# Sparse cross-attention and a mixture of experts in one loop: new places for the same pieces of work on four engines

## The chip, the cores and the metric

One core of one Trainium2 chip runs the whole kernel. The metric is the device time of one execution in microseconds (us). The kernel is written against the engines directly: every engine has its own list of instructions, and semaphores order them.

## The reference

The input is `x` of 16 batches with 256 tokens of 256 features, and a context of 77 tokens for each batch. All is fp32.

```
x   = x + Wo(attn(q = Wq·ln(x) + bq, k = Wk·ctx + bk, v = Wv·ctx + bv)) + bo
      attn = sparsemax(q·k / 4) · v             16 heads of 16 features
      sparsemax(s) = max(s - tau, 0), with tau so that each row sums to 1
out = x + moe(ln(x))
      logits = gate·ln(x);  top 2 of 8 by logits + lb_bias
      weights = sigmoid of the two, divided by their sum
      moe = sum over chosen experts of weight · W2(relu(W1·ln x)^2), plus one shared expert of weight 1
```

## The kernel before

**Tiles.** A batch is two tiles (t = 0, 1) of 128 tokens, one token on each partition. The scores S of a tile are 128 x 16 heads x 77 keys. The sparsemax threshold tau of each row comes from a guess out of the eight largest scores and four Newton rounds. All eight experts are computed for all tokens; the weights of the experts that were not chosen are 0. The shared expert is piece 0, the eight others are pieces 1 to 8.

**One batch's way through the engines.** These are the pieces (functions) that the lists below name, with their lines.

- `new_stats` (VectorE), `new_rstd` (GpSimd, L318), `new_norm` (ScalarE, L552), `new_turned`, `new_queries`, `new_scores` (TensorE and ScalarE, L1052 and L594): layer norm, queries, scores. `new_keys` (GpSimd, L326) makes the block-diagonal keys `k_diag` that the scores need.
- `new_tau` (VectorE, L1621): the eight largest of each row, 16 instructions a tile.
- `subtract` (GpSimd, L350, by the helper of L346): round r, tile t: over = S - tau. In round 0 five small instructions ahead of it make the guess for tau. Rounds 1 to 3 wait for VectorE's new tau.
- `sign_or_relu` (ScalarE, L610 and L612): the signs of `over` in rounds 0 to 2, its relu in round 3.
- `round_sum` (VectorE, L1632), `round_fold` (L1646), `round_count` (L1652), `round_lean` (L1641), `round_step` (L1658 to L1668): the sum of |over| of a tile, the count of positive entries by folding the signs, `lean` from tau and the key sums, and the step, whose last instruction writes tau. `last_sum`, `last_step` do round 3.
- `mid_subtract` (GpSimd), `mid_attention` (ScalarE): the attention itself. `mid_magnitude` (VectorE, L1689), `mid_tolerance` (GpSimd), `mid_tolerance_sum`, `mid_verdict` (VectorE, L1703), `late_unsettled` (TensorE, L1077), `late_verdict` (VectorE, L1709: it reads the count from PSUM), `late_settle` (VectorE, L1717: it loads the count into a register and branches): the check that all rows have converged. Only behind it may TensorE read the attention.
- `late_pieces` (TensorE, L1091): ten transposes of the attention for each tile; `late_heads` (L1103): attention times values; `late_output` (L1121): the output product Wo.
- `new_residual` (GpSimd, L341): xb = x + bo. `late_residual` (VectorE, L1757): x1 = output product + xb. `late_stats`, `late_rstd`, `late_norm`, `late_turned`, `late_route`, `late_sigmoids`, `late_gate`, `late_pick`, `late_weights`, `late_weight_roots`, `late_roots`: the second layer norm and the weights of the experts, spread over the engines.
- `layer1` (TensorE, L1151), `old_shared` (ScalarE) or `old_gates` (VectorE, L1799), `old_square` (ScalarE, L670), `layer2` (TensorE, L1164): the nine pieces of the feed-forward. `old_finish` (VectorE, L1807): the last sum, y.

**The order.** Each engine executes its list in order. `turn(b, ...)` is one turn of it: a batch b in its first Newton rounds, b-1 in its last ones and then in its output product, b-2 and b-3 in the feed-forward. The lists of the turns up to 6 are written out by hand in `fill`; from turn 7 on the function `turn` is used. The waits stand inside the pieces, so that they go with a piece wherever it is put. Three of them matter in the text:

```python
# layer1(f, p, i, c), TensorE: piece i may overwrite h_ps once piece i-2 has been gated
pe.wait_ge(gated.sem, gated.at(f, i - 1))
# late_residual(m, p), VectorE, for each tile t
dve.wait_ge(wo_done.sem, wo_done.at(m, t + 1))
# load_x(b, p), SyncE
sp.wait_ge(xn_ready.sem, xn_ready.at(b - 2))
sp.wait_ge(xb_ready.sem, xb_ready.at(b - 2))
```

**The queue of SyncE.** Its turn b issues, in this order: on even turns 25 small copies of values (`place_values`), the load of x for batch b+2 (`load_x`, L251), the store and the spreading of the experts' weights of batch b-1 (`spread_weights`, L255 and L260), and the output of batch b-2 (`store`, L266). It is not changed. The bias `bo` is loaded at the start from ScalarE's queue (L543).

## Time and profile before

| | |
|---|---|
| median of 3 runs | 810.07 us (806.54, 810.07, 810.37) |
| span of the profiled execution | 806.7 us, which is also taken as its own time |
| TensorE (PE) | 748.7 us busy, 93% |
| VectorE (DVE) | 629.3 us, 78% |
| GpSimd (POOL) | 524.8 us, 65% |
| ScalarE (ACT) | 464.8 us, 58% |
| DMA | 34.81 MB, mean 43 GB/s |

The runs give one time each; the span of the profiled execution lies at the low end of them. In the profile a row of a timeline has the start in us from the beginning of the span, the duration, the engine, the line of the kernel, the operation with its tiles, the number of instructions that were merged into the row, and in brackets how long the engine had been idle before and for whom it waited. PE is TensorE's matrix product; one fp32 matmul of the program is two such instructions.

### The profile page before, as it was taken

How to read it: one execution, taken by the hardware profiler on the slowest of the kernel's cores; microseconds unless marked ns; L12 is line 12 of the kernel's file. 1: busy time of each engine (PE TensorE's matmuls, PEld its weight loads, DVE VectorE, ACT ScalarE, POOL GpSimd, SP SyncE). 2: the span in 40 equal slices, each digit the busy share in tenths (PEclk: the TensorE clock that was granted, in tenths of full speed). 3: DMA queues.
4: the chain of work that ended last, by engine and by line, in shares of the span. 5: the costliest groups of instructions: out<-in, count | busy, mean ns of one | idle time of the engine just before them, and what ended most of it. 6: DMA issues, size and time to landing. Idle time of an engine off the chain costs nothing.

```text
span 806.7 us, 14068 instructions
## 1 busy us (share of the span) xinstructions
PE 748.7 (93%) x4512; PEld 612.7 (76%) x4512; DVE 629.3 (78%) x1827; ACT 464.8 (58%) x778; POOL 524.8 (65%) x585
## 2 busy tenths in 40 slices
PE   5457798899999999999999999999999999999998
PEld 4345676677887878788787878888887878787887
DVE  2877688698979889798979798897989797883221
ACT  3455475566657575666666575766666665655221
POOL 1767676767767767867687677768676777673100
PEclk9888998999999999999999999999999999999999
DMA  9310020101020001201020100201020101101010
GB/s 272 119 21 14 1 61 15 67 14 55 17 56 30 30 37 20 68 27 53 18 71 14 66 15 9 67 28 53 19 70 27 54 16 20 42 14 66 2 66 13
DMA packets 41050, 34.81 MB, mean 43 GB/s; under 512 B 23409, under 2 KB 38926, under 8 KB 38926
## 3 DMA queue, kind: packets, MB, share of 16 engines
q1 hardware_dynamic: 39713, 33.45, 13.7%
q10 hardware_dynamic: 1261, 0.44, 0.3%
q8 instruction: 36, 0.59, 0.3%
q14 instruction: 40, 0.33, 0.1%
HBM read 28.30 MB, written 4.33 MB: 40 GB/s over the span
## 4 chain that ended last, share of the span: by engine, by line
DVE 43%; POOL 23%; issue 16%; PE 14%; ACT 3%; DVEq 1%; DMA 0%; POOLq 0%; ACTq 0%
POOL over L346 15%; DVE fsum L1632 9%; DVE top L1625 7%; PE y_ps L1164 6%; DVE fold_a L1646 5%; PE h_ps L1151 5%; DVE g L1799 3%; POOL roots L414 3%; POOL attn L346 2%; DVE lean L1641 2%; DVE fsum L1672 2%; ACT over L612 2%; DVE fold_b L1652 1%; DVE unsettled L1703 1%; DVE f_stats L1597 1%
## 5 line engine op out<-in xcount | busy, mean ns | idle before, releaser
L346 POOL TENSOR_TENSOR over<-S,tau 128x1232 f32<-128x1232 f32 x128 | 286.8, 2256 | 109.1 <-DVE tau L1668 106.3
L1164 PE MATMUL y_ps<-w_sb,hid 128*128 128x256 f32 x1152 | 284.7, 383 | 3.6 <-ACT hid L670 2.7
L1151 PE MATMUL h_ps<-x1nT,w_sb 128*128 128x256 f32 x1152 | 286.9, 386 | 0.3 <-DVE g L1799 0.3
L1164 PEld LDWEIGHTS y_ps<-w_sb,hid 128*128 128x128 f32 x1152 | 212.8, 191 | 37.9 <-issue 7.7
L1151 PEld LDWEIGHTS h_ps<-x1nT,w_sb 128*128 128x128 f32 x1152 | 214.0, 192 | 30.4 <-issue 2.6
L610 ACT ACTIVATE signs<-over 128x1232 bf16<-128x1232 f32 x96 | 118.2, 1233 | 71.7 <-POOL over L346 71.1
L1799 DVE SCALAR_TENSOR_TENSOR g<-h_ps,sw_all 128x512 f32<-128x512 f32 x128 | 86.5, 684 | 78.9 <-ACT hid L670 44.2
L1632 DVE TENSOR_REDUCE fsum<-over 128x16 f32<-128x1232 f32 x96 | 137.2, 1429 | 13.7 <-POOL over L346 11.2
L670 ACT ACTIVATE hid<-g 128x512 f32<-128x512 f32 x144 | 89.5, 624 | 83.1 <-PE y_ps L1164 56.0
L346 POOL TENSOR_TENSOR attn<-S,tau 128x1232 f32<-128x1232 f32 x32 | 71.4, 2252 | 42.8 <-DVE tau L1679 42.8
L1625 DVE MAX8 top<-S 128x8 f32<-128x77 f32 x512 | 74.5, 221 | 6.7 <-ACT S L600 6.7
L1672 DVE TENSOR_REDUCE fsum<-over 128x16 f32<-128x1232 f32 x32 | 45.8, 1435 | 36.0 <-ACT over L612 36.0
L1646 DVE TENSOR_TENSOR fold_a<-signs 128x640 bf16<-128x640 bf16 x96 | 53.6, 571 | 2.5 <-ACT signs L610 2.5
L625 ACT ACTIVATE attnT<-s_ps 128x512 f32<-128x512 f32 x64 | 37.8, 593 | 30.4 <-PE s_ps L1091 29.6
L1091 PE MATMUL s_ps<-ident,attn 128*128 128x128 f32 x320 | 44.5, 278 | 8.6 <-DVEq L1717 8.1
L1091 PEld LDWEIGHTS s_ps<-ident,attn 128*128 128x128 f32 x320 | 36.3, 139 | 18.3 <-DVEq L1717 14.2
L612 ACT ACTIVATE over<-over 128x1232 f32<-128x1232 f32 x32 | 39.1, 1229 | 10.7 <-POOL over L346 10.7
L617 ACT ACTIVATE attn<-attn 128x1232 f32<-128x1232 f32 x32 | 39.1, 1230 | 5.6 <-POOL attn L346 5.4
L598 ACT ACTIVATE S<-s_ps 128x936 f32<-128x936 f32 x32 | 30.4, 950 | 19.3 <-PE m_ps L1064 19.3
L1658 DVE TENSOR_REDUCE den<-fold_b 128x32 f32<-128x640 bf16 x48 | 39.3, 818 | 1.2
L1103 PE MATMUL m_ps<-attnT,v_block 128*32 128x256 f32 (+1 forms) x544 | 38.4, 384 | 0.1
L414 POOL TENSOR_TENSOR roots<-roots,exponents 128x6 f32<-128x6 f32 x16 | 25.8, 1613 | 13.4 <-DVE roots L1789 13.4
(106 smaller groups left out, 922.8 us busy)
## 6 DMA issues: line engine op xcount, KB each, us to landing
sw_all<-sw_scratch SPq DMA_DIRECT2D x16, 1024.0 KB, 4.7
x_sb<-in_x SPq DMA_DIRECT2D x16, 256.0 KB, 2.8
w_sb<-in_w SPq DMA_DIRECT2D x2, 2048.0 KB, 12.7
out_y<-wk_sb SPq DMA_DIRECT2D x16, 256.0 KB, 2.1
sw_all<-in_ctx SPq DMA_DIRECT2D x1, 1078.0 KB
v_block<-v_all SPq DMA_DIRECT2D x56, 9.6 KB
wk_sb<-in_wk SPq DMA_DIRECT2D x1, 256.0 KB, 4.4
wq_sb<-in_wq SPq DMA_DIRECT2D x1, 256.0 KB, 4.4
```

The lines of the kernel that those rows point to most:

```text
L346: return pool.tensor_tensor(dst, S[:, p, t, :, 0:NK], tau[:, p, t].rearrange("p (h o) -> p h o", o=1).broadcast_to([P, NH, NK]), ALU.subtract)
L610: act.activation(signs[:, p, t, :, 0:NK], over[:, p, t], ACT.Sign).then_inc(sign_done[p].sem, 1)
L612: act.activation(over[:, p, t], over[:, p, t], ACT.Relu).then_inc(relu_done[p].sem, 1)
L670: act.activation(hid[:, i % 2], g[:, i % 2], ACT.Square).then_inc(hid_ready.sem, 1)
L1091: last = pe.transpose(s_ps[0:rows, i, c % 4 * P:(c % 4 + 1) * P], flat[:, c * P:c * P + rows], ident[:])
L1151: last = pe.matmul(h_ps[:, i % 2, c, :], w1_sb[:, e, k, c * P:(c + 1) * P], x1nT[:, p, k, :], start=(k == 0), stop=(k == KC - 1))
L1164: last = pe.matmul(y_ps[:, t, :], hid[:, i % 2, c, t * P:(t + 1) * P], w2_sb[:, e, c, :], start=(i == 0 and t == 0 and c == 0), stop=(i == ...
L1625: last = dve.max(top8[:, t, h], S[:, p, t, h, 0:NK])
L1632: dve.tensor_reduce(fsum[:, p, t * NH:(t + 1) * NH], over[:, p, t], AX.X, ALU.add, apply_absolute_value=True).then_inc(f_summed[p].sem, 1)
L1646: dve.tensor_tensor(fold_a[:, p, t], signs[:, p, t, :, 0:SW // 2], signs[:, p, t, :, SW // 2:], ALU.add).then_inc(signs_folded[p].sem, 1)
L1672: dve.tensor_reduce(fsum[:, p, t * NH:(t + 1) * NH], over[:, p, t], AX.X, ALU.add).then_inc(f_summed[p].sem, 1)
L1799: dve.scalar_tensor_tensor(g[:, i % 2], h_ps[:, i % 2], 0.0, sw_all[:, p, e:e + 1, :].broadcast_to([P, KC, TOK]), ALU.max, ALU.mult).then_ ...
```

## The change

No instruction is added or removed, no wait is changed and no tile: pieces of work change places in the lists of TensorE, VectorE, ScalarE and GpSimd. In the first turns nearly every turn has another order; then the function `turn` of each engine. SyncE's list is as before.

The function `turn`, GpSimd:

```diff
             def turn(b, p, q, ahead, new, mid, late, old, aged):
-                if old:
-                    new_residual(b - 3, q)
                 if aged:
                     late_rstd(b - 4)
...
                 if old:
                     subtract(b - 3, q, 3, 0)
                     subtract(b - 3, q, 3, 1)
+                    new_residual(b - 3, q)
                 if late:
                     new_keys(b - 2)
```

The function `turn`, VectorE:

```diff
                 if mid:
+                    round_lean(b - 1, q, 2)
                     round_sum(b - 1, q, 2, 0)
...
+                if late:
+                    late_weights(b - 2)
+                if mid:
                     round_fold(b - 1, q, 2, 1)
-                if late:
-                    late_weights(b - 2)
-                if mid:
-                    round_lean(b - 1, q, 2)
                     round_count(b - 1, q, 2)
...
                     last_step(b - 1, q)
+                    mid_magnitude(b - 1, q)
                 if ahead:
                     new_stats(b + 1, q)
-                if mid:
-                    mid_magnitude(b - 1, q)
                 if new:
                     new_tau(b, p, 0)
                     new_tau(b, p, 1)
                 if late:
                     old_gates(b - 2, p, 1)
+                if old:
+                    old_finish(b - 3, q)
                 if mid:
                     mid_tolerance_sum(b - 1)
                     mid_verdict(b - 1)
+                if late:
+                    old_gates(b - 2, p, 2)
+                if mid:
+                    late_verdict(b - 1)
+                    late_settle(b - 1, q)
                 if new:
                     round_sum(b, p, 0, 0)
-                if mid:
-                    late_verdict(b - 1)
-                    late_settle(b - 1, q)
-                if late:
-                    old_gates(b - 2, p, 2)
-                if new:
+                    round_sum(b, p, 0, 1)
                     round_fold(b, p, 0, 0)
-                    round_sum(b, p, 0, 1)
                     round_fold(b, p, 0, 1)
+                    round_lean(b, p, 0)
                     round_count(b, p, 0)
-                    round_lean(b, p, 0)
                     round_step(b, p, 0)
-                if old:
-                    old_finish(b - 3, q)
+                    round_lean(b, p, 1)
                 if late:
                     old_gates(b - 2, p, 3)
-                if new:
-                    round_lean(b, p, 1)
-                    round_sum(b, p, 1, 0)
                 if mid:
                     late_residual(b - 1, q)
                     late_stats(b - 1, q)
                 if new:
+                    round_sum(b, p, 1, 0)
+                    round_sum(b, p, 1, 1)
                     round_fold(b, p, 1, 0)
                     round_fold(b, p, 1, 1)
-                    round_sum(b, p, 1, 1)
```

The next turn of VectorE begins as before: `round_count` and `round_step` of round 1, the gates of pieces 4 and 5, `late_gate`.

In the function `turn` of ScalarE, `new_norm(b + 1)` goes from ahead of `late_heads` to behind `late_norm`, the squares of pieces 0 and 1 go to an earlier place, the square of piece 7 goes ahead of `new_turned(b, 1)`, and the sign of round 0, tile 1, goes behind the first tile's transposes. In that of TensorE, layer 1 of piece 0 goes ahead of `new_queries` with its first half, the transposes of a tile stand together, layer 2 of pieces 0 to 2 stands together behind the output product, and layers 1 and 2 of pieces 6, 7 and 3, 4 alternate.

In the first turns, from `fill`, GpSimd (the first lines), ScalarE (around the relu of batch 0) and TensorE (the output product of batch 1):

```diff
             def fill():
                 new_rstd(0)
+                new_residual(0, 0)
                 new_keys(0)
-                new_keys(1)
+                new_residual(1, 1)
+                new_rstd(1)
                 subtract(0, 0, 0, 0)
                 subtract(0, 0, 0, 1)
+                new_keys(1)
...
                 subtract(1, 1, 0, 1)
-                new_residual(1, 1)
+                new_rstd(2)
                 subtract(1, 1, 1, 0)
                 subtract(1, 1, 1, 1)
-                new_keys(2)
                 subtract(1, 1, 2, 0)
                 late_rstd(0)
-                new_rstd(2)
                 subtract(1, 1, 2, 1)
+                new_residual(2, 0)
+                new_keys(2)
...
                 sign_or_relu(0, 0, 2, 0)
+                pair_context(5)
                 sign_or_relu(0, 0, 2, 1)
-                new_queries(1)
                 new_scores(1, 1, 0)
-                pair_context(5)
                 sign_or_relu(0, 0, 3, 0)
+                pair_keys(5)
+                new_scores(1, 1, 1)
                 sign_or_relu(0, 0, 3, 1)
-                new_scores(1, 1, 1)
...
                 late_pieces(1, 0, 0)
                 late_pieces(1, 0, 1)
+                layer1(0, 0, 5, 1)
                 late_pieces(1, 0, 2)
+                layer1(0, 0, 6, 0)
                 late_pieces(1, 1, 0)
-                layer2(0, 3, 0)
+                late_pieces(1, 1, 1)
+                layer1(0, 0, 6, 1)
                 layer2(0, 3, 1)
-                late_pieces(1, 1, 1)
                 late_pieces(1, 1, 2)
                 late_heads(1)
+                layer1(0, 0, 7, 0)
                 late_output(1, 0)
                 late_output(1, 1)
```

In the first turns of VectorE, `round_lean` of rounds 1 and 2 and `mid_magnitude` go behind the step before them in most turns, and `key_sums` and `old_finish` change places. `late_residual` and `late_stats` stand ahead of both sums of round 1 in turns 4 and 5.

## Rows read from the trace of the kernel before

**Rows 1.** The page: the span, and part 1 for TensorE (busy, share, instructions).

```profile
span 806.7 us, 14068 instructions
...
PE 748.7 (93%) x4512; PEld 612.7 (76%) x4512; DVE 629.3 (78%) x1827; ACT 464.8 (58%) x778; POOL 524.8 (65%) x585
```

**Rows 2.** Windows: one steady turn; busy time and count of each engine, clock, DMA.

```profile
288.01:332.67 44.66, 44.07 (x282) 36.35 (x276) 38.88 (x115) 28.51 (x48) 32.81 (x37) 1.00 0.15 40
```

**Rows 3.** Timeline of TensorE, one steady turn: start, us, line, operation, count, idle before.

```profile
295.38 0.24 PE L1077 MATMUL s_ps<-ones,unsettled 128*1 128x1 f32 x4
...
297.28 1.09 PE L1091 MATMUL s_ps<-ident,attn 128*128 128x128 f32 x8 [0.51 <-DVEq L1717]
...
304.65 1.89 PE L1121 MATMUL m_ps<-wo_sb,OT 128*128 128x256 f32 x8
...
313.98 2.84 PE L1151 MATMUL h_ps<-x1nT,w_sb 128*128 128x256 f32 x12
```

**Rows 4.** Timeline of VectorE, the same turn.

```profile
293.97 0.75 DVE L1703 SCALAR_TENSOR_TENSOR unsettled<-asum,tol_sum 128x2 f32<-128x2 f32 x1
...
296.10 0.14 DVE L1709 CAST unsettled_count<-s_ps 1x1 int32<-1x1 f32 x1
...
304.08 1.22 DVE L1641 SCALAR_TENSOR_TENSOR lean<-tau,S 128x32 f32<-128x32 f32 x1
...
306.62 0.74 DVE L1757 TENSOR_TENSOR x<-m_ps,xb 128x256 f32<-128x256 f32 x2
...
309.68 1.43 DVE L1632 TENSOR_REDUCE fsum<-over 128x16 f32<-128x1232 f32 x1
311.03 0.48 DVE L1652 TENSOR_TENSOR fold_b<-fold_a 128x640 bf16<-128x640 bf16 x1
...
313.12 1.28 DVE L1799 SCALAR_TENSOR_TENSOR g<-h_ps,sw_all 128x512 f32<-128x512 f32 x2
```

**Rows 5.** Timeline of GpSimd, the same turn.

```profile
292.46 2.25 POOL L346 TENSOR_TENSOR over<-S,tau 128x1232 f32<-128x1232 f32 x1
...
302.98 4.46 POOL L346 TENSOR_TENSOR over<-S,tau 128x1232 f32<-128x1232 f32 x2 [3.18 <-DVE tau L1668]
...
322.65 4.46 POOL L346 TENSOR_TENSOR over<-S,tau 128x1232 f32<-128x1232 f32 x2
327.06 0.71 POOL L331 TENSOR_TENSOR k_diag<-kT,head_of 128x312 f32<-128x312 f32 x1
```

**Rows 6.** View of line 1689 (mid_magnitude): durations in ns, least, median, most.

```profile
L1689 DVE SCALAR_TENSOR_TENSOR tol<-tau x16: 191/856/862, 63.6 to 732.1; 128x32 f32<-128x32 f32 x16
```

**Rows 7.** Timeline of all engines at the end of batch 1's Newton chain.

```profile
105.25 0.19 DVE L1689 SCALAR_TENSOR_TENSOR tol<-tau 128x32 f32<-128x32 f32 x1
105.30 2.26 POOL L346 TENSOR_TENSOR attn<-S,tau 128x1232 f32<-128x1232 f32 x1 [2.24 <-DVE tau L1679]
```

**Rows 8.** Lines view: the residual on GpSimd, busy us, mean ns, idle before.

```profile
L341 POOL TENSOR_TENSOR xb<-x_sb,bo_sb 128x512 f32<-128x512 f32 x16 | 20.7, 1295 | 0.0
```

**Rows 9.** Timeline of SyncE's queue in the steady turn: issues.

```profile
325.29 0.46 SPq L251 DMA_DIRECT2D x_sb<-in_x  x1
...
328.26 0.34 SPq L260 DMA_DIRECT2D sw_all<-sw_scratch  x1
```

**Rows 10.** DMA view: issues by line, KB each, us from issue to landing.

```profile
sw_all<-sw_scratch SPq DMA_DIRECT2D x16, 1024.0 KB, 4.7
...
bo_sb<-in_bo ACTq DMA_DIRECT2D x1, 128.0 KB, 11.2
```

**Rows 11.** Timeline of ScalarE in the first 66 us.

```profile
4.30 0.37 ACTq L543 DMA_DIRECT2D bo_sb<-in_bo  x1
...
56.64 0.43 ACT L571 ACTIVATE hid<-h_ps 128x308 f32<-128x308 f32 x1 [5.31 <-PE y_ps L1029]
```

**Rows 12.** Timeline of TensorE in the first 66 us: the first scores.

```profile
16.36 0.41 PE L1064 MATMUL s_ps<-k_diag,qT 32*128 32x156 f32 x3 [0.57 <-ACT qT L591]
```

**Rows 13.** Timeline of GpSimd in batch 1's round 2.

```profile
89.12 2.24 POOL L346 TENSOR_TENSOR over<-S,tau 128x1232 f32<-128x1232 f32 x1
```

More of the change, by code:

```diff
@@ L482, in fill @@
                 subtract(3, 1, 1, 1)
-                new_residual(3, 1)
                 late_rstd(2)
+                new_keys(4)
                 subtract(3, 1, 2, 0)
@@ L490, in fill @@
                 subtract(3, 1, 3, 1)
-                new_keys(4)
+                new_rstd(5)
                 mid_subtract(3, 1, 0)
@@ L496, in fill @@
                 subtract(4, 0, 0, 1)
-                new_rstd(5)
                 subtract(4, 0, 1, 0)
@@ L672, in fill @@
             def fill():
+                new_norm(0, 0)
                 pair_context(0)
-                new_norm(0, 0)
                 new_turned(0, 0)
@@ L725, in fill @@
                 pair_keys(7)
-                new_norm(2, 0)
                 late_sigmoids(0)
@@ L789, in fill @@
                 old_square(1, 2)
-                new_norm(4, 0)
+                old_square(1, 3)
                 sign_or_relu(3, 1, 1, 0)
@@ L923, in turn @@
                     old_square(b - 3, 5)
+                if new:
+                    new_turned(b, 0)
                 if late:
@@ L963, in turn @@
                     late_pieces(b - 1, 1, 2)
+                    late_heads(b - 1)
+                if new:
+                    sign_or_relu(b, p, 1, 0)
                 if late:
-                    old_square(b - 2, 1)
+                    old_square(b - 2, 2)
+                if new:
+                    sign_or_relu(b, p, 1, 1)
+                if mid:
+                    late_norm(b - 1, q)
                 if ahead:
@@ L1866, in fill @@
                 round_fold(1, 1, 1, 1)
-                round_lean(1, 1, 1)
                 round_count(1, 1, 1)
@@ L1884, in fill @@
                 last_step(1, 1)
-                mid_magnitude(1, 1)
                 old_gates(0, 0, 1)
@@ L1888, in fill @@
                 new_tau(2, 0, 0)
+                mid_magnitude(1, 1)
+                new_tau(2, 0, 1)
                 old_gates(0, 0, 3)
-                new_stats(3, 1)
-                new_tau(2, 0, 1)
+                old_gates(0, 0, 4)
                 mid_tolerance_sum(1)
                 mid_verdict(1)
-                old_gates(0, 0, 4)
+                round_fold(2, 0, 0, 0)
                 late_verdict(1)
@@ L1929, in fill @@
                 last_step(2, 0)
-                key_sums(4)
+                mid_magnitude(2, 0)
                 new_stats(4, 0)
-                mid_magnitude(2, 0)
                 new_tau(3, 1, 0)
                 old_finish(0, 0)
+                old_gates(1, 1, 1)
+                new_tau(3, 1, 1)
                 mid_tolerance_sum(2)
-                new_tau(3, 1, 1)
                 mid_verdict(2)
-                old_gates(1, 1, 1)
+                round_fold(3, 1, 0, 0)
                 late_verdict(2)
@@ L2137, in turn @@
                     mid_verdict(b - 1)
-                if new:
-                    round_sum(b, p, 0, 0)
+                if late:
+                    old_gates(b - 2, p, 2)
                 if mid:
```

522 lines of the change are left out of this document (257 added, 265 removed).

## The prediction, made before the changed kernel ran

> **What bounds the kernel now.** I read the page first: a span of 806.7 us with TensorE busy for 748.7 of it [rows 1]. A busy share of 93% does not say what sets the pace, so next came the table of windows for one steady turn: 44.66 us long, of which TensorE is busy 44.07, VectorE 38.88 and GpSimd 32.81 [rows 2]. TensorE is within 0.59 us of being full, yet the three-engine Newton chain runs just as long. To see which of the two waits, I followed one turn on the timelines.
>
> Let x be the moment when the transposes of attention start, 297.28; they waited 0.51 there for VectorE's check of the last batch (late_settle) [rows 3]. TensorE's output product starts 7.37 behind x (304.65), and as its eight matmuls take 1.89 it ends at x+9.26. Layer 1 of piece 6 starts at x+16.70 (313.98) [rows 3]; it needs the gate of piece 4. On VectorE the residual starts at x+9.34 (306.62), the second tile's sum of round 1 at 309.68, the fold for the count at 311.03 = x+13.75, and the two gates at 313.12, 0.64 each, so the gate of piece 4 is there at x+16.5 [rows 4]: only 0.2 before TensorE asks for it. From piece 6 to the next turn's count of unsettled rows TensorE has 26.06 (295.38 + 44.66 - 313.98) [rows 3]. From the cast that reads the count, 296.10 [rows 4], to the transposes is 1.18. So every turn is one ring: check, transposes, output product, residual, statistics, Newton step, gate, layer 1, check. Anything put into it lengthens the turn.
>
> **The steady turn, nine turns (b = 7 to 15).** The parts that touch the ring:
>
> (a) round_lean of round 1 moves to just behind the write of tau. Before, it took 1.22 us instead of the usual 0.2, because it met GpSimd's subtraction that began at 302.98 [rows 4, 5]: it ended just where the first of the two subtractions (2.23 of 4.46) did. mid_magnitude has the same trouble: median 856 ns, least 191 [rows 6]. Directly behind the tau write it took 0.19, starting 0.05 before GpSimd's subtraction [rows 7]. I take 0.19 for both: 1.0 and 0.67 saved. If GpSimd came first, each would cost up to 2.2. The Trainium skill ("SBUF — State Buffer", section "Who interferes with whom") says why order matters: a VectorE operation with two SBUF inputs and a GpSimd operation that reads SBUF exclude each other, and whichever issues first holds the shared ports for its whole length. By that rule a VectorE that came second would lose in both places; what that gives is a rival below.
>
> (b) old_finish moves out of this stretch to ahead of the check. It costs there about the 0.67 that mid_magnitude frees, and the verdict (293.97, held until the subtraction from 292.46 ends) [rows 4, 5] is reached no later. The first tile's sum moves behind late_settle, so the cast follows the count directly, and x comes about 0.4 earlier against the Newton chain. TensorE gains nothing from that unless it is ready.
>
> (c) The loss. In round 1 the first tile's sum stood ahead of the residual, in time in which VectorE had to wait for the output product anyway. Now late_residual and late_stats come first and both sums behind them. The second half of the residual cannot start before the output product ends, x+9.3. What lies between 306.62 and 309.68 (3.06: residual pair, statistics, two folds), less the first half of the residual (0.33), plus two sums of 1.35 (311.03 - 309.68), leads to x+9.3+2.73+2.70 = x+14.73 for the fold; it was x+13.75. VectorE now idles ahead of the residual, so what (a) and (b) free here is lost. The gate of piece 4 is then done at 14.73+2.09+0.64 = x+17.46, and TensorE, ready at x+16.5 to 16.7, waits about 0.9.
>
> (d) The new turn: 17.5 to piece 6, 26.06 to the count, about 0.4 for count and semaphores (an estimate from the 0.24 of the matmuls), 1.18 for cast and check: 45.15 against 44.66. **Plus 0.5 a turn, 4.5 in nine.** Bounds: TensorE's floor (minus 0.59 a turn) and, with a whole sum and the gate exposed (1.35+0.64, less the 0.5 of waiting before), plus 1.5.
>
> (e) On GpSimd, new_residual moves from the start of the turn to behind round 3's subtractions. They run from 322.65 for 4.46; the key tile stood at 327.06 [rows 5], and a residual takes 1.3 [rows 8]. GpSimd waits there for the Newton step anyway, so it costs GpSimd nothing. But SyncE's queue is moved past too: the load of x waits for xb, and the storing and spreading of the expert weights are queued behind it. Load issue 325.29, spread issue 328.26, 2.97 later [rows 9]; landing takes 4.7 [rows 10]. Now the load is issued at about 322.65+4.46+1.3 = 328.4, and the weights land at 328.4+2.97+4.7 = 336.1. Their first user is the gate about 0.9 ahead of the verdict, 293.97+44.66-0.9 = 337.7 [rows 4]. So 1.6 of slack: nothing, but thin.
>
> (f) ScalarE's new_norm behind late_norm, the squares earlier, TensorE's pieces in other places: the same set stands between each pair of waits, and new_queries moves one piece (0.87) later. Cover for S is then about 0.1 on VectorE and more on GpSimd. I take nothing.
>
> **The first turns.** Batch 0: new_residual(0) now stands ahead of the first key tile and waits for the bias bo, issued at 4.30 [rows 11] and landing 11.2 later [rows 10], 15.5. With 1.3 [rows 8] and 0.7 for the key tile [rows 5] the first scores start at 17.5 instead of 16.36 [rows 12]: plus 1.1. Against that, ScalarE's relu of batch 0 stood behind a context copy that waited 5.31 for TensorE [rows 11]; it now stands ahead of what held it, worth about 2.5, and two lean blocks give 0.5. Sum minus 1.8 (from plus 1.1 to minus 5.3). Turn 1: new_rstd(2) leaves the gap ahead of the subtraction at 89.12 [rows 13], about 1.0, but ScalarE's sign behind the sigmoids stays last; minus 0.3 (0 to minus 1). Turns 2 to 6 differ each: some get the output product later (layer-1 pieces now stand among the transposes), some the verdict earlier. Going through them in the same way gave minus 1.3, at best minus 4, at worst plus 2. **First turns: minus 3.4, between minus 8 and plus 1.**
>
> **Sum.** 4.5 - 3.4 = plus 1.1 on the profiled execution's 806.7. The median of the runs shown, 810.07, is 3.4 above it, so 811.2. About 0.5%, 4 us, is what a measurement of this kernel can tell from no change.
>
> **The rivals.** *The port is lost.* If GpSimd wins the shared ports, mid_magnitude holds VectorE until the first subtraction ends (2.2) with the layer-norm statistics (1.6) and new_tau behind it; the top values come 1.3 late for GpSimd's guess. 1.3 in nine turns and most of that in a few of the first: plus 12, 823. It speaks against this that the row in [rows 7] shows VectorE first, at the same pair of instructions. Deciding point: the start of lean or magnitude behind GpSimd's. Slower, chance 0.10.
>
> *The weights come late.* Should the load, store and spread take over 1.6 longer than computed in (e), the gate at the head of the check waits, with verdict, check and transposes queued behind it. At 1.0 late, nine turns give plus 9, 820. Chance 0.08.
>
> *TensorE's floor.* If the residual is ready sooner than I hold, the wait in (c) is not there and the turn falls to TensorE's own work, 44.07 [rows 2]: 9 x 0.59 = 5.3, with the first turns minus 8.7, 801.4. For it: the idle time exists, and two stalls are removed. Against it: x+9.3 is TensorE's own pace. Deciding point: the gate of piece 4 before x+16.5. Chance 0.20.
>
> **How the numbers follow.** My case has 0.62; where the first turns give back nothing it ends above plus 4 (0.15 of it), where they give all, below minus 4 (0.04), and within 0.5% in 0.43. Faster: 0.20+0.04 = 0.24. Slower: 0.10+0.08+0.15 = 0.33. Same: 0.43. The likeliest case's own range is 806 to 817. The range of 8 in 10 reaches from the floor case, 801, to the weights case, 820, and leaves out the lost port.
>
> **What would show it.** In the changed profile: a turn of 45.1 to 45.2; TensorE waiting some 0.9 on VectorE's gate in front of layer 1 of piece 6, and less than 0.5 in front of the transposes; VectorE idle ahead of the residual; magnitude and lean at 0.19; first scores at about 17.5; weights landing under 2 us before their gate. It is wrong if the turn is 44.1 or less with no wait at piece 6 (floor), if lean or magnitude show 2 us (port), or if the first gate waits for the spread (weights).

## The result, and the profile after

The changed kernel takes 835.49 us (median of 4 runs, 834.10 to 839.73) against 809.42 for the kernel before on the same chip: ratio 1.0346, interval 1.0311 to 1.0380. (A ratio here and below is taken over the single runs and is not the quotient of the two medians, which is 1.0322.) The forecast was 811.2 with a range of 801 to 820.

The page after, answering to [rows 1]: the span, and part 1 for TensorE.

```profile
span 833.2 us, 14068 instructions
...
PE 760.1 (91%) x4512; PEld 620.6 (74%) x4512; DVE 612.2 (73%) x1827; ACT 462.7 (56%) x778; POOL 518.0 (62%) x585
```

The same 4512 instructions kept TensorE busy 11.4 us longer (760.1 against 748.7), so the 26.5 us that the span grew are 11.4 of longer busy time and 15.1 more of idle time. To see where, I took GpSimd's first subtraction of the attention of each batch as a milestone (us from the start):

| batch | 0 | 1 | 2 | 3 | 4 | 5 | 6 | 15 | end |
|---|---|---|---|---|---|---|---|---|---|
| before | 62.12 | 105.30 | 150.91 | 196.44 | 241.07 | 285.72 | 330.37 | 732.17 | 806.7 |
| after | 62.69 | 106.86 | 153.19 | 199.37 | 247.62 | 293.24 | 340.41 | 758.54 | 833.2 |

Up to batch 6 the change lost 10.0; in the nine turns to batch 15 it lost 16.3 (418.13 against 401.80, 46.46 a turn against 44.65); behind that 0.1. One execution is one reading: in other executions, told below, batch 6 comes at 329.74 to 331.90 with the first turns of before (e2, e8, e11) and at 341.73 to 342.23 with those of the change (e1, e5, e9), so the 10.0 is good to some 2. The view of windows over eight of the steady turns, first before, then after (length, busy time of TensorE and its weight loads, VectorE, ScalarE, GpSimd, then TensorE's granted clock, DMA share, GB/s):

```profile
375.01:732.17 357.16, 352.16 (x2163) 290.84 (x2164) 309.64 (x897) 226.59 (x372) 260.60 (x286) 1.00 0.12 37
```

```profile
386.99:758.54 371.55, 360.55 (x2176) 297.20 (x2175) 296.36 (x897) 225.69 (x373) 256.51 (x286) 0.98 0.12 39
```

Eight turns are 14.4 longer: TensorE's idle time grew from 5.0 to 11.0, and its busy time by 8.4 at a granted clock of 0.98. VectorE, meanwhile, has 13 less to do: the long `lean` of round 1 and the long magnitude are gone as forecast, and it did not help.

One steady turn on TensorE, answering to [rows 3]:

```profile
397.10 0.24 PE L1078 MATMUL s_ps<-ones,unsettled 128*1 128x1 f32 x4
...
406.33 1.89 PE L1122 MATMUL m_ps<-wo_sb,OT 128*128 128x256 f32 x8
...
416.65 1.49 PE L1152 MATMUL h_ps<-x1nT,w_sb 128*128 128x256 f32 x4 [1.10 <-DVE g L1800]
417.93 1.91 PE L1165 MATMUL y_ps<-w_sb,hid 128*128 128x256 f32 x4
419.63 1.56 PE L1152 MATMUL h_ps<-x1nT,w_sb 128*128 128x256 f32 x4
421.03 1.03 PE L1165 MATMUL y_ps<-w_sb,hid 128*128 128x256 f32 x4
```

and on VectorE, answering to [rows 4], with GpSimd's subtraction behind it:

```profile
397.48 0.14 DVE L1710 CAST unsettled_count<-s_ps 1x1 int32<-1x1 f32 x1
...
404.99 0.21 DVE L1642 SCALAR_TENSOR_TENSOR lean<-tau,S 128x32 f32<-128x32 f32 x1
...
407.50 0.42 DVE L1758 TENSOR_TENSOR x<-m_ps,xb 128x256 f32<-128x256 f32 x1 [1.70 <-PE m_ps L1122]
408.26 0.42 DVE L1758 TENSOR_TENSOR x<-m_ps,xb 128x256 f32<-128x256 f32 x1 [0.34 <-PE m_ps L1122]
...
410.20 2.77 DVE L1633 TENSOR_REDUCE fsum<-over 128x16 f32<-128x1232 f32 x2
...
413.81 0.49 DVE L1653 TENSOR_TENSOR fold_b<-fold_a 128x640 bf16<-128x640 bf16 x1
...
415.91 1.28 DVE L1800 SCALAR_TENSOR_TENSOR g<-h_ps,sw_all 128x512 f32<-128x512 f32 x2
```

```profile
405.03 4.49 POOL L346 TENSOR_TENSOR over<-S,tau 128x1232 f32<-128x1232 f32 x2 [3.98 <-DVE tau L1669]
```

The transposes start at x = 398.99. VectorE idles 1.70 for the output product, both sums stand behind the residual, the fold starts at x+14.82 (forecast x+14.73), and TensorE waits 1.10 for the gate ahead of layer 1 of piece 6 (forecast 0.9). What the forecast had not is the next three rows: the pieces of four instructions start 1.28, 1.70 and 1.40 apart, where the next ones start 0.86 apart. The view of windows over the 5 us behind each of the nine such waits shows why:

```profile
369.37:374.37 5.00, 5.00 (x15) 4.10 (x16) 3.49 (x11) 2.93 (x3) 4.75 (x6) 0.66 0.00 0
416.65:421.65 5.00, 5.00 (x15) 4.14 (x16) 3.49 (x11) 2.93 (x3) 4.75 (x6) 0.66 0.06 7
463.61:468.61 5.00, 5.00 (x23) 4.43 (x24) 4.93 (x13) 2.93 (x3) 4.82 (x5) 1.00 0.00 0
508.88:513.88 5.00, 5.00 (x15) 4.14 (x16) 3.49 (x11) 2.93 (x3) 4.75 (x6) 0.66 0.06 7
555.84:560.84 5.00, 5.00 (x15) 4.13 (x16) 3.87 (x12) 2.94 (x3) 4.75 (x6) 0.66 0.01 2
603.10:608.10 5.00, 5.00 (x23) 4.43 (x24) 4.93 (x13) 2.93 (x3) 4.83 (x5) 1.00 0.04 4
648.37:653.37 5.00, 5.00 (x15) 4.13 (x16) 3.51 (x11) 2.93 (x3) 4.75 (x6) 0.66 0.00 0
695.34:700.34 5.00, 5.00 (x23) 4.43 (x24) 4.93 (x13) 2.93 (x3) 4.83 (x5) 1.00 0.05 7
740.92:745.92 5.00, 5.00 (x15) 4.14 (x16) 3.49 (x11) 2.93 (x3) 4.75 (x6) 0.66 0.00 0
```

Behind six of nine equal waits of 1.1 the granted clock is 0.66 over 5 us, and TensorE does 15 instructions instead of 23: 8 x 0.216 = 1.7 lost. A part of the 5 us runs at the lower level, 1.2 GHz, as this window of 1 us shows; four microseconds later, from 421.65, the same view has 1.00, which is 2.4 GHz.

```profile
417.65:418.65 1.00, 1.00 (x4) 0.82 (x3) 1.00 (x6) 0.30 (x1) 1.00 (x2) 0.50 0.18 25
```

Where the clock stays at 1.00, the distance from one piece 6 to the next is 45.27 to 45.58 (463.61 to 508.88, for one); behind a fall it is 46.96 to 47.28 (508.88 to 555.84). Five of the falls lie in the eight turns above, and 5 x 1.7 = 8.5 is about the 8.4 by which TensorE's busy time grew. What decides between the six and the three stays open.

### The profile page after: what moved, and what is told of

Read it like the earlier page. It is cut to its first block, busy times and chain, and to the rows that moved or that the text cites. A ratio compares the mean times of both kernels' runs of the same rounds, so it can differ in the third digit from the quotient of the medians.

```text
span 833.2 us, 14068 instructions
## 1 busy us (share of the span) xinstructions
PE 760.1 (91%) x4512; PEld 620.6 (74%) x4512; DVE 612.2 (73%) x1827; ACT 462.7 (56%) x778; POOL 518.0 (62%) x585
## 4 chain that ended last, share of the span: by engine, by line
PE 52%; DVE 11%; issue 5%; POOL 5%; DVEq 1%; ACT 1%; DMA 0%; POOLq 0%; ACTq 0%; SPq 0%
PE h_ps L1152 19%; PE y_ps L1165 18%; DVE fsum L1633 4%; PE m_ps L1104 4%; PE s_ps L1092 3%; PE m_ps L1122 3%; POOL over L346 2%; PE m_ps L1049 2%; PE s_ps L1065 2%; DVE fold_a L1647 1%; POOL attn L346 1%; DVE g L1800 1%; DVE f_stats L1598 1%; DVE top L1626 1%; DVEq L1715 1%
## 5 line engine op out<-in xcount | busy, mean ns | idle before, releaser
L1152 PE MATMUL h_ps<-x1nT,w_sb 128*128 128x256 f32 x1152 | 297.9, 391 | 10.0 <-DVE g L1800 10.0
L1165 PE MATMUL y_ps<-w_sb,hid 128*128 128x256 f32 x1152 | 290.7, 390 | 0.8 <-ACT hid L669 0.8
L1152 PEld LDWEIGHTS h_ps<-x1nT,w_sb 128*128 128x128 f32 x1152 | 217.6, 195 | 41.6 <-DVE g L1800 11.3
L1165 PEld LDWEIGHTS y_ps<-w_sb,hid 128*128 128x128 f32 x1152 | 217.9, 194 | 38.2 <-issue 7.9
L1633 DVE TENSOR_REDUCE fsum<-over 128x16 f32<-128x1232 f32 x96 | 136.1, 1430 | 25.7 <-POOL over L346 11.4
L1647 DVE TENSOR_TENSOR fold_a<-signs 128x640 bf16<-128x640 bf16 x96 | 49.3, 526 | 3.8 <-ACT signs L609 3.4
L624 ACT ACTIVATE attnT<-s_ps 128x512 f32<-128x512 f32 x64 | 35.5, 598 | 25.1 <-PE s_ps L1092 25.0
L1092 PE MATMUL s_ps<-ident,attn 128*128 128x128 f32 x320 | 42.5, 276 | 4.8 <-DVEq L1718 3.8
L414 POOL TENSOR_TENSOR roots<-roots,exponents 128x6 f32<-128x6 f32 x16 | 24.0, 1501 | 20.8 <-DVE roots L1790 20.8
```

Of the source, the lines that this page charges most:

```text
L1092: last = pe.transpose(s_ps[0:rows, i, c % 4 * P:(c % 4 + 1) * P], flat[:, c * P:c * P + rows], ident[:])
L1152: last = pe.matmul(h_ps[:, i % 2, c, :], w1_sb[:, e, k, c * P:(c + 1) * P], x1nT[:, p, k, :], start=(k == 0), stop=(k == KC - 1))
L1165: last = pe.matmul(y_ps[:, t, :], hid[:, i % 2, c, t * P:(t + 1) * P], w2_sb[:, e, c, :], start=(i == 0 and t == 0 and c == 0), stop=(i == ...
L1633: dve.tensor_reduce(fsum[:, p, t * NH:(t + 1) * NH], over[:, p, t], AX.X, ALU.add, apply_absolute_value=True).then_inc(f_summed[p].sem, 1)
L1647: dve.tensor_tensor(fold_a[:, p, t], signs[:, p, t, :, 0:SW // 2], signs[:, p, t, :, SW // 2:], ALU.add).then_inc(signs_folded[p].sem, 1)
```

## The experiments

**Is it the late sum?** e1 puts one piece back in the changed kernel; e2 moves the same piece in the kernel before, and with it the second tile's sum, which goes ahead of the folds as in the change.

```diff
+                if new:
+                    round_sum(b, p, 1, 0)
                 if mid:
                     late_residual(b - 1, q)
                     late_stats(b - 1, q)
                 if new:
-                    round_sum(b, p, 1, 0)
                     round_sum(b, p, 1, 1)
```

> The changed kernel with one piece put back: in the steady turn VectorE takes the first tile's sum of round 1 ahead of the residual again. Theory (the late sum makes TensorE wait 1.1 us before layer 1 of piece 6, and the matmuls behind that wait run at half clock): the wait at piece 6 is gone or under 0.3, the granted clock is 1.00 in all steady turns, a turn takes 44.1 to 44.7, and the ten turns from 293 to 758 give back about 18 to 20: 814 to 817 in all. Rival (the new places of TensorE's, ScalarE's or GpSimd's pieces cost the time): turns stay at 46 or more, 830 to 836. Rival (only the wait counts, the clock falls for another reason): about 1 a turn comes back, turns of 45.5, 825 to 827, and the clock still drops to 0.96 in most turns.

Measured: 821.77 (ratio 1.0143, 1.0114 to 1.0172). Eight steady turns:

```profile
386.35:744.85 358.50, 353.41 (x2176) 291.36 (x2175) 295.15 (x897) 223.13 (x372) 256.88 (x285) 1.00 0.13 40
```

44.8 a turn, a clock of 1.00, 13.7 of the 26.1 back. The expected 814 to 817 was missed, since more is lost ahead of the steady turns than the 7.5 taken from the trace up to batch 5 (the turn from batch 5 to 6 is still 47.15).

The edit of e2, in the kernel before:

```diff
-                    round_sum(b, p, 1, 0)
                 if mid:
                     late_residual(b - 1, q)
                     late_stats(b - 1, q)
                 if new:
+                    round_sum(b, p, 1, 0)
+                    round_sum(b, p, 1, 1)
                     round_fold(b, p, 1, 0)
                     round_fold(b, p, 1, 1)
-                    round_sum(b, p, 1, 1)
```

> The kernel before with one piece moved: in the steady turn both sums of round 1 stand behind the residual and its statistics on VectorE, as in the change. Theory: TensorE waits about 1 us before layer 1 of piece 6 and the clock falls behind it in most turns, 45.2 to 46.6 a turn, plus 5 to 19: 815 to 829. Rival (the other moves cost the time): 44.65 a turn as before, 808 to 811.

Measured: 826.29 (ratio 1.0208, 1.0168 to 1.0249), 46.3 a turn.

```profile
378.39:748.83 370.44, 357.85 (x2180) 296.26 (x2180) 309.02 (x897) 226.36 (x372) 258.95 (x285) 0.99 0.12 36
```

So the place of the first tile's sum is the steady loss: e1 moves it alone, and e8 below has the second sum and the rest of VectorE's new turn without it and takes 44.70 a turn. All else that the change does to the steady turn is worth the 0.15 between 44.8 and 44.65.

**Do first turns and steady turns add up?** e3 takes the lists of the first turns (`fill`) from before and `turn` from after; e4 the other way round.

> First turns of the kernel before, steady turns of the changed one, on all four engines. If first turns and steady turns add up as the two traces show them (7.5 lost up to 293 us, 18.8 in the ten turns behind): about 828 (826 to 831), attention of batch 5 at about 286. Rival (the steady turns are slow because of the state that the first turns leave): 809 to 815.

> First turns of the changed kernel, steady turns of the kernel before. If the parts add up: 817 (814 to 819), with steady turns of 44.65. By the prediction's term for the first turns, minus 3.4: 806. Rival (steady turns are slow because of the state that the first turns leave): 828 or more.

Measured: e3 829.65 (ratio 1.0220, 1.0183 to 1.0256), e4 817.96 (1.0084, 1.0059 to 1.0110) with turns of 44.65 behind batch 6. Against the 810.15 of the kernel before, measured beside them, the two losses are 19.5 and 7.8, together 27.3; the change lost 26.1. They add up, and the first turns lose, where the prediction had a gain.

**Is it the wait or the clock?** e5 gives TensorE something to do in the wait. The matmuls' result is read by nobody.

```diff
                 if mid:
                     late_route(b - 1, q)
+                if mid and late and new:
+                    for k in range(4):
+                        pe.matmul(m_ps[:, 1, 0:TOK], wq_sb[:, 0, 0:P], x1nT[:, q, 0, :], start=True, stop=True)
                 if late:
                     layer1(b - 2, p, 6, 0)
```

> The changed kernel with four idle matmuls of 128x256 (0.86 us, their result is read by nobody) on TensorE between the gate's logits and layer 1 of piece 6, where it otherwise waits 1.1 for VectorE. The late sum and its wait stay. Theory (the wait costs the granted clock, and the clock costs the rest): TensorE's idle time at piece 6 falls to about 0.25, the clock stays at 1.00, every steady turn takes 45.4 to 45.7, and about 8 to 10 us come back: 825 to 828. Rival (the clock falls for another reason, or matmuls are slow because of it elsewhere): the turns stay at 46.5 and the time at 834 to 837.

Measured: 830.06 (ratio 1.0259, 1.0233 to 1.0284), 45.78 a turn. The size was wrong: an fp32 matmul is two instructions here, and the four took 1.8 us, longer than the wait:

```profile
415.35 1.97 PE L1571 MATMUL m_ps<-x1nT,wq_sb 128*128 128x256 f32 x8
417.16 1.03 PE L1152 MATMUL h_ps<-x1nT,w_sb 128*128 128x256 f32 x4
```

Even so it is faster than without them. e9 has two:

```diff
-                    for k in range(4):
+                    for k in range(2):
```

> As the run with idle matmuls, but two of them: in that run four took 1.73 (415.35 to 417.16), not 0.86, and so held piece 6 up by some 0.6 behind the gate. Theory (wait and clock are two separate prices): with 0.86 of idle matmuls the wait that is left is about 0.25, the clock stays at 1.00, a turn takes 45.3 to 45.6 instead of 45.78, and the time is 826 to 829. Rival (the clock needs the whole wait filled): the clock falls again, turns of 46 and more, 831 or more.

Measured: 827.28 (ratio 1.0241, 1.0216 to 1.0267), 45.34 a turn over nine turns; the window over the last eight of them, then one turn:

```profile
387.12:750.27 363.15, 359.85 (x2208) 296.18 (x2207) 295.92 (x897) 224.80 (x372) 256.82 (x285) 1.00 0.13 40
```

```profile
460.58 1.11 PE L1571 MATMUL m_ps<-x1nT,wq_sb 128*128 128x256 f32 x4
461.82 1.13 PE L1152 MATMUL h_ps<-x1nT,w_sb 128*128 128x256 f32 x4
```

Added work makes the kernel 8.2 us faster, and the clock is back at 1.00. The eight turns are now 6.0 longer than before, 363.15 against 357.16. That is the price of the late gate alone, and it equals the growth of idle time above (11.0 - 5.0); the other 8.4 is the clock. With e1, where TensorE waits at piece 6 only once, for 0.5, and the clock does not fall either, this shows the wait as the cause of the fall.

**The first turns.** e7 is e4 with the first two residuals on GpSimd put back behind subtractions.

```diff
                 new_rstd(0)
-                new_residual(0, 0)
                 new_keys(0)
-                new_residual(1, 1)
                 new_rstd(1)
...
                 subtract(0, 0, 1, 1)
+                new_residual(0, 0)
...
                 subtract(1, 1, 0, 1)
+                new_residual(1, 1)
```

> First turns of the changed kernel, steady turns of the kernel before, but GpSimd makes the first two residuals behind subtractions of round 1 again instead of ahead of the key tiles, so that no key tile waits for the bias. Theory (the wait for the bias is part of what the first turns lost): first scores at 16.4 to 17.0 instead of 18.5, attention of batch 0 1.5 to 2 earlier, and 1 to 2 us less: 816 to 817. Rival (the first turns lose their time on TensorE behind batch 0, and what batch 0 gains is lost in a wait there): 817.5 to 818.5.

Measured: 812.98 (ratio 1.0048, 1.0034 to 1.0062), a larger gain than the theory had. In the changed kernel GpSimd's start, and TensorE's first scores, were

```profile
16.21 1.26 POOL L341 TENSOR_TENSOR xb<-x_sb,bo_sb 128x512 f32<-128x512 f32 x1 [9.02 <-DMA bo_sb<-in_bo]
17.43 0.71 POOL L331 TENSOR_TENSOR k_diag<-kT,head_of 128x312 f32<-128x312 f32 x1
```

```profile
18.24 0.64 PE L1065 MATMUL s_ps<-k_diag,qT 32*128 32x156 f32 x3 [5.34 <-issue]
```

and with the residuals put back the first scores are

```profile
15.16 0.41 PE L1064 MATMUL s_ps<-k_diag,qT 32*128 32x156 f32 x3 [0.56 <-ACT qT L591]
```

The milestones of e4, e7 and e10 (which is told below), beside the kernel before:

| batch | 0 | 1 | 2 | 3 | 4 | 5 | 6 |
|---|---|---|---|---|---|---|---|
| before | 62.12 | 105.30 | 150.91 | 196.44 | 241.07 | 285.72 | 330.37 |
| e4, new first turns | 63.31 | 107.72 | 154.04 | 200.22 | 248.49 | 294.10 | 340.08 |
| e7, residuals put back | 58.69 | 103.02 | 149.33 | 195.48 | 243.74 | 289.32 | 335.28 |
| e10, batch 0 new, then old | 58.05 | 100.94 | 145.47 | 192.14 | 236.77 | 281.41 | 326.02 |

The residual ahead of the key tile cost 4.6 at batch 0 and 4.8 at batch 6. The rest of batch 0's new order is a gain of 3.4 (58.69 against 62.12). Batch 0 varies between executions, but these two steps are larger: its milestone lies at 57.17 to 58.69 in e7, e10, e13 and e14, at 62.12 to 63.63 in the five traces with the first turns of before, and at 62.69 to 64.29 in the six with the residual ahead.

But the turns behind it, batch 0 to batch 6, take 276.6 in the new order and 268.3 in the old one: 8.3 lost. Most of this is waiting, not clock. The view of windows from batch 0 to batch 6, first e7, then e10, which has the old order behind batch 0:

```profile
58.69:335.28 276.59, 246.90 (x1496) 198.82 (x1496) 219.60 (x660) 161.39 (x273) 192.17 (x211) 0.96 0.11 34
```

```profile
58.05:326.02 267.97, 244.74 (x1497) 198.27 (x1498) 224.01 (x660) 163.00 (x273) 193.01 (x210) 0.96 0.12 35
```

TensorE idles 29.7 in the one and 23.2 in the other, 6.5 of the 8.6 between them, and the granted clock is 0.96 in both.

Of the 10.0 that the changed kernel lost up to batch 6, 1.2 lie in the turn from batch 5 to 6, where the function `turn` is already at work: it takes 47.17, against 45.98 in e4, which differs only in having the `turn` of before. VectorE's list has there a long `lean` again, the one of round 2, which the change puts ahead of that round's first sum:

```profile
324.15 1.96 DVE L1642 SCALAR_TENSOR_TENSOR lean<-tau,S 128x32 f32<-128x32 f32 x1
```

It ends with GpSimd's second subtraction (321.58 + 4.46). In the nine turns behind it takes 0.52 each, where it took 0.20 before. That it makes the 1.2 was not tested.

e6 asks whether TensorE's list loses it in the worst turn, 3 to 4. Against e4 it has

```diff
                 new_scores(4, 0)
-                new_scores(4, 1)
                 layer2(1, 7, 1)
                 layer1(2, 0, 0, 1)
+                new_scores(4, 1)
...
                 layer1(2, 0, 2, 0)
-                late_unsettled(3)
                 layer2(1, 8, 1)
                 layer1(2, 0, 2, 1)
+                late_unsettled(3)
```

> First turns of the changed kernel, steady turns of the kernel before, and in TensorE's list for turn 4 two pieces stand between the two score products again and two more ahead of the count of unsettled rows, as before the change. Theory (in that turn TensorE asks 1.5 too early for the score bank and 1.6 too early for the verdict, and runs at half clock behind it): the turn from 200 to 248 falls from 48.3 to 44.7 to 45.5, and the time from 818 to 814 to 815.5. Rival (VectorE's or ScalarE's order makes the verdict late): the waits move to other pieces, the turn stays over 47, 817 to 818.

Measured: 817.82 (ratio 1.0103, 1.0076 to 1.0130). The turn fell from 48.27 to 46.70, half of what was expected. TensorE's wait for the PSUM bank of the scores, which ScalarE has to empty (1.5 in e4), is gone, that for the verdict stays at 1.2 (it was 1.6), and new waits of 0.7 for gates and 0.6 for the check stand behind it. The total shows no gain: the runs lie at 816.31 to 818.80, those of e4 at 817.15 to 818.62. In the traced execution the attention of batch 1 was already 1.6 later than in e4, in turns that the edit does not touch.

e14 is e7 with e6's edit, and on VectorE

```diff
                 round_step(2, 0, 1)
+                late_gate(1)
                 round_lean(2, 0, 2)
                 old_gates(0, 0, 7)
                 round_sum(2, 0, 2, 0)
-                late_gate(1)
```

> First turns of the changed kernel with the first two residuals put back (813.0 in that run), steady turns of the kernel before; TensorE's score products of batch 4 apart and the count behind them two pieces later; on VectorE the gate of batch 1 ahead of round 2's sum again. Theory (single places in the lists make TensorE wait: 2.3 for the gate in the turn from batch 1 to batch 2, and 1.5 for the score bank later): the turn from attention of batch 1 to that of batch 2 falls from 46.3 to 44.3 to 45, the one from batch 3 to batch 4 from 48.3 to 46.7, and the time to 809.5 to 811. Rival (the waits move on to the next place, since VectorE's Newton chain sets those turns): turns as before the edit, 812.5 to 813.5.

Measured: 812.80 (ratio 1.0072, 1.0045 to 1.0098), no better than e7. The view of waits of TensorE from batch 0 to batch 3 (us in total, times, longest), first e7, then e14:

```profile
PE m_ps L1040 <- DVE biased L1769: 3.0, 2, 2.3
```

```profile
PE m_ps L994 <- POOL sw L425: 3.6, 1, 3.6
```

The wait of 2.3 for the gate is gone, and TensorE waits 3.6 at the next piece that depends on the same batch, for the weights that GpSimd makes; that turn grew from 46.31 to 48.11, while turn 3 to 4 fell to 47.24. The rival holds for this turn: a wait moved to the next place.

e12 is e7 with TensorE's and ScalarE's whole `fill` of before.

> First turns: TensorE and ScalarE in the order of the kernel before, VectorE and GpSimd in the new one with the first two residuals put back; steady turns of the kernel before. The kernel to compare with has all four engines new and takes 276.6 from attention of batch 0 to that of batch 6, the kernel before 268.3. Theory (TensorE's list loses it: it asks too early for scores, counts and gates): 268 to 271. Rival (VectorE's and GpSimd's lists lose it): 275 or more.

Measured: 827.53 (ratio 1.0247, 1.0221 to 1.0274), 289.0 from batch 0 to batch 6, longer than either full set of lists. This told nothing about which engine loses: TensorE waits 10.4 on VectorE's gates in seven places, probably because the two halves of the lists are made for different orders.

**What could be kept.** e10 is the kernel before with batch 0 alone in the new order (GpSimd up to `mid_tolerance(0, 0)`, ScalarE up to `sign_or_relu(0, 0, 3, 1)`, TensorE up to `late_unsettled(0)`, VectorE up to `mid_magnitude(0, 0)`), with the residuals where e7 has them, and then the old lists without what is done already.

> The kernel before, with batch 0 (up to its last step on VectorE and to its relu on ScalarE) in the new order, the first two residuals left where they were. Theory (the new order gains 3.4 in batch 0 once the residual is not ahead of the key tile, and the turns behind batch 0 lose 8.3 by their own order): attention of batch 0 at 58 to 59.5, the turns behind it as before, 805 to 807.5. Rival (what batch 0 gains is lost behind it because TensorE has nothing ready): 809 to 811.

Measured: 802.89 (6 runs, 802.52 to 804.37) against 808.79 for the kernel before, measured beside it: ratio 0.9940, 0.9921 to 0.9960, faster than the theory had. It beats both kernels. Batch 0's gain, 4.1 there, is still 4.4 at batch 6 (last row of the table).

**Why the earlier cast gave nothing.** e8 is the kernel before with VectorE's new `turn`, but the sum of e1 in its old place.

> The kernel before with VectorE's steady turn alone in the new order, except that the first sum of round 1 stays ahead of the residual: lean and magnitude directly behind the write of tau, the last residual ahead of the verdict, the first tile's sum of round 0 behind the check instead of ahead of its cast. Theory (that part of the change is a gain, because the cast follows the count directly): TensorE's wait ahead of attention's transposes falls from 0.5 to about 0.2, a turn takes 44.3, and the time is 806 to 808. Rival (the sums of round 0 come later by as much, and the ring is as long as before): 44.6 to 44.8 a turn, 809 to 812.

Measured: 809.49 (ratio 1.0020, 0.9996 to 1.0044), 44.70 a turn. TensorE, then VectorE:

```profile
386.33 0.24 PE L1077 MATMUL s_ps<-ones,unsettled 128*1 128x1 f32 x4
...
388.22 1.09 PE L1091 MATMUL s_ps<-ident,attn 128*128 128x128 f32 x8 [0.49 <-DVEq L1717]
```

```profile
386.71 0.15 DVE L1709 CAST unsettled_count<-s_ps 1x1 int32<-1x1 f32 x1 [0.18 <-PE s_ps L1077]
```

The cast follows the count by 0.38 instead of 0.72 [rows 3, 4]. In the turn shown the transposes still follow the count by 1.89 (1.90 before), and so in three of nine turns; in the other six they follow it by 1.56 to 1.58. The view of waits of TensorE over eight turns (us in total, times, longest), first before, then e8:

```profile
PE s_ps L1091 <- DVEq L1717: 4.4, 8, 0.8
```

```profile
PE s_ps L1091 <- DVEq L1717: 2.3, 8, 0.5
```

The wait ahead of the transposes fell by half, and the turn kept its length: the rival's numbers. e11 splits layer 1 of piece 3 and puts the count between its halves, in the kernel before; `layer1` calls `late_unsettled` between its two products if `between` is given.

```diff
-                    layer1(b - 2, p, 3, 0)
-                if mid:
-                    late_unsettled(b - 1)
-                if late:
+                    layer1(b - 2, p, 3, 0, between=b - 1 if mid else None)
                     layer1(b - 2, p, 3, 1)
+                elif mid:
+                    late_unsettled(b - 1)
```

> The kernel before; in the steady turn TensorE takes the count of unsettled rows between the two halves of layer 1 of piece 3, first column block, that is 0.43 earlier, so that one and a half pieces instead of one stand between the count and the transposes. Theory (from the count to the transposes it is a fixed 1.55 to 1.9, whatever VectorE does in between, and TensorE waits 0.5 of it in every turn): the wait ahead of the transposes falls to about 0.1, a turn takes 44.2 to 44.3, and 3 to 5 come off: 804 to 807. Rival (the verdict is not there so early, because GpSimd's subtraction holds it): the wait moves ahead of the count, 44.6, 808 to 811.

Measured: 808.46 (ratio 1.0000, 0.9982 to 1.0019), 44.62 a turn. The count was 0.43 earlier against the pieces around it, but VectorE's cast stood behind a sum, and the wait ahead of the transposes stayed at 0.49. From the count to the transposes it now took 2.32, so this is no fixed 1.55 to 1.9 whatever VectorE does in between, and the theory is not borne out.

```profile
383.37 1.44 DVE L1633 TENSOR_REDUCE fsum<-over 128x16 f32<-128x1232 f32 x1
384.72 0.14 DVE L1710 CAST unsettled_count<-s_ps 1x1 int32<-1x1 f32 x1
```

> The kernel before with batch 0 in the new order (as the run that took 802.9), with the count of unsettled rows 0.43 earlier on TensorE, and with VectorE's steady turn in the new order, first sum of round 1 still ahead of the residual. Theory (two things hold the transposes equally: the latency of 1.55 from the count, and VectorE's sum ahead of the cast, so that moving one alone gave nothing): TensorE's wait ahead of the transposes falls from 0.5 to under 0.2, a turn takes 44.2 to 44.4 instead of 44.62, and the time is 799 to 801.5. Rival (a third thing holds the ring, the residual or the gate of piece 4): 44.6 to 44.8, 802.5 to 805.

e13 has e10, e11 and e8 together. Measured: 804.43 (ratio 0.9952, 0.9933 to 0.9971), 44.67 a turn. TensorE, then VectorE:

```profile
381.40 1.09 PE L1091 MATMUL s_ps<-ident,attn 128*128 128x128 f32 x8 [0.29 <-DVEq L1718]
...
388.74 1.89 PE L1121 MATMUL m_ps<-wo_sb,OT 128*128 128x256 f32 x8
...
398.26 1.99 PE L1153 MATMUL h_ps<-x1nT,w_sb 128*128 128x256 f32 x8
```

```profile
389.55 1.44 DVE L1633 TENSOR_REDUCE fsum<-over 128x16 f32<-128x1232 f32 x1 [1.55 <-POOL over L346]
390.90 0.74 DVE L1758 TENSOR_TENSOR x<-m_ps,xb 128x256 f32<-128x256 f32 x2
```

The wait ahead of the transposes is 0.29 here, and over eight turns

```profile
PE s_ps L1091 <- DVEq L1718: 0.8, 3, 0.3
```

instead of 4.4, and the turn did not move. The residual now starts behind the first sum of round 1, which waited 1.55 for GpSimd, 0.4 after the output product has ended (388.74 + 1.73). The rival holds: TensorE's 0.5 ahead of the transposes does not set the turn. What does is not shown, as no run shortened it. TensorE itself is close to full there, idle for 2.75 of these eight turns' 357.34 (5.0 before). The likely reading is the Newton chain of three engines: in the view of the critical chain, followed through one steady turn (e13 from 369.75 to 414.45, the kernel before from 330.37 to 375), the rows are VectorE's and GpSimd's, with one of ScalarE's in the kernel before, and none is TensorE's; but a part of that chain is time that the view puts down to no engine.

## Why the prediction was wrong

**(a), the ports: right for the two that it names.** The `lean` of round 1 took 0.21 directly ahead of GpSimd's subtraction (404.99 against 405.03), and the view of the line of mid_magnitude, answering to [rows 6], is

```profile
L1690 DVE SCALAR_TENSOR_TENSOR tol<-tau x16: 182/192/193, 62.6 to 758.5; 128x32 f32<-128x32 f32 x16
```

The Trainium skill's rule ("SBUF — State Buffer", section "Who interferes with whom"), that whichever of the two issues first keeps the ports, fits: behind the write of tau the magnitude took under 0.2 in all 16 batches. The `lean` of round 2 is in neither (a) nor a rival. It now begins inside GpSimd's subtraction and is the slower for it: 1.96 in one turn, 0.52 in nine.

**(b), x 0.4 earlier: right in most turns, and worth nothing.** With the cast directly behind the count, the transposes follow the count by 1.55 to 1.57 in five of the changed kernel's nine steady turns, by 1.86 to 1.89 in three and by 1.79 in one; before, it was 1.90 to 1.92 in eight of nine. So the 1.18 that (d) has behind the cast held in five turns (0.38 + 1.18 = 1.56). Why the others take 0.3 longer stays open. e8 and e13 show that a turn does not get shorter by it: the check, a part of the prediction's ring, is not what holds the turn at 44.66.

**(c), the late gate: right to 0.2.** Fold at x+14.82, wait of 1.10, in all nine turns. e1 and e8 show that the first tile's sum makes it.

**(d), the price of the wait: one of the two steps that failed, 16.3 measured for 4.5.** The mechanism was right, and "45.15 against 44.66" is near what a turn takes when the clock holds: 45.27 from piece 6 to piece 6, 45.34 in e9. The wait alone cost 6.0 in eight turns, of which I had 4. But the sum took TensorE's own 26.06 between piece 6 and the next count as fixed. Behind six of nine waits they ran at a lower clock, 8.4 more in eight turns, and that term was neither in the sum nor in the upper bound: plus 1.5 a turn, where 1.81 was measured.

**(e), residual and weights: right.** The spread was issued at 387.94; with the 4.6 that such a load takes in the median of this trace it landed at 392.5, and its gate started at 394.88. The slack was 2.3, where 1.6 was forecast.

```profile
387.94 0.33 SPq L260 DMA_DIRECT2D sw_all<-sw_scratch  x1
```

**The first turns: the other step that failed, minus 3.4 forecast, plus 10.0 measured.** Batch 0's own new order gave 3.4 to 4.1 (forecast 3.0, relu and lean; with the 1.1 below that is minus 1.9 for batch 0, not 1.8). The residual for the bias was forecast at 1.1, with the bias landing at 15.5 and by comparing with the first scores of before, 16.36 [rows 12]. The residual began at 16.21, and with nothing in the way the new order has the first scores at 15.16, so the residual cost 3.1 there and 4.6 by the attention. And "turns 2 to 6: minus 1.3" is the largest error: with turn 1 (forecast minus 0.3) they lost 8.3. I went through them turn by turn, looking at which pieces come earlier, and not at which waits of TensorE lose the work that covered them. The runs show that these lists lose it as a whole (e7 against e10), most of it as idle time of TensorE; that single places do it was tried twice (e6, e14) and not confirmed. Which places do it stays open.

**The rivals.** None of the three came as written: the lean of round 1 and the magnitude kept the ports, the weights were in time, and there was a wait at piece 6. The lost port came only for the lean of round 2, which was not considered. The 0.33 for slower was carried by lost ports, late weights and first turns that give nothing back; a clock that falls behind the wait and first turns that lose 10 were in none of them.

## What to carry to other kernels

A wait put into the engine that bounds the kernel can be paid twice: by its own length, and by the speed of what runs behind it; look at the granted clock in the few microseconds behind each wait, and where a wait can't be removed, even useless matmuls in it can pay. A piece that stands where its engine waits anyway is free there and only there: before it is moved behind the wait's end, follow what stands behind it to the engine that bounds. In a hand-written start, change one batch at a time and keep what gains; here batch 0's new order was worth about 5 us on its own, and the change as a whole lost 26.

## What the runs showed of the hardware that was not expected

The granted clock fell to 0.66 over the 5 us behind a wait of 1.10 on a TensorE that was otherwise busy without a gap over 0.5, in six of nine equal cases, and not in the other three; what decides between them stays open. With 0.86 us of idle matmuls in that wait it was 1.00 over all eight turns of e9. The Trainium skill ("TensorE: Matmul & The Clock Gate", section "A second HAM failure mode: psum-queue depth-cycling") tells of a kernel whose short idle spells between groups of matmuls made the clock swing and cost throughput; this trace agrees in kind, with fp32 and one wait a turn: 8.4 us in eight turns.

The check of one count, read by a cast, loaded into a register and branched on, took 1.18 from the start of the cast to the first matmul behind it in most turns of e8 (0.38 and 1.56 behind the count, six of nine) and 0.3 more in the other three.
